# Attention scores from two fp32r parts instead of three bf16 parts, two batches side by side in the rows

**Profiler page.** One profiled execution on the slowest core, in us unless ns is written; L12 is line 12 of the kernel. 1 busy time (PEld: TensorE's weight loads), 2 busy tenths in 40 slices (PEclk: granted clock), 3 DMA queues, 4 the chain that ended last, 5 costly groups with the idle time before them and its releaser, 6 DMA issues.

```text
span 1009.0 us, 22160 instructions
## 1 busy us (share of the span) xinstructions
PE 899.0 (89%) x7874; PEld 693.5 (69%) x7874; DVE 823.0 (82%) x1453; ACT 721.9 (72%) x1283; POOL 709.2 (70%) x486
## 2 busy tenths in 40 slices
PE   1567899999999999999999999999999999999986
PEld 0233577777777777777777777777777777777776
DVE  5788678888988888888888888988888889887624
ACT  1245677877777778777877787778777877776763
POOL 4455677777787777778777777787777777873353
PEclk9998899999999999999999999999999999999998
DMA  4668877666766766667677766776776567656120
GB/s 143 83 96 112 116 116 116 100 112 103 127 115 110 118 107 105 112 106 127 111 111 119 109 101 109 114 123 110 113 124 94 109 101 127 119 87 100 45 51 21
DMA packets 168540, 106.52 MB, mean 106 GB/s; under 512 B 25584, under 2 KB 159984, under 8 KB 168432
## 3 DMA queue, kind: packets, MB, share of 16 engines
q1 hardware_dynamic: 168432, 105.12, 63.4%
HBM read 36.11 MB, written 8.91 MB: 45 GB/s over the span
## 4 chain that ended last, share of the span: by engine, by line
DVE 29%; PE 27%; DMA 15%; SPq 10%; issue 9%; POOL 6%; ACT 5%; ACTq 0%; DVEq 0%; POOLq 0%
DVE cnt L653 12%; DMA stack<-parts 10%; DVE mx L692 10%; SPq L337 7%; PE y_bank L907 5%; PE u_bank L869 5%; PE score L854 5%; PE max L842 3%; PE ga L810 2%; DMA stack<-mparts 2%; POOL qk L296 2%; POOL hid_lo L423 2%; DVE st L626 2%; PE ga L777 2%; PE gb L777 2%
## 5 line engine op out<-in xcount | busy, mean ns | idle before, releaser
L568 ACT ACTIVATE probs<-score 128x512 f32<-128x512 f32 x512 | 289.7, 594 | 104.4 <-PE score L854 104.4
L692 DVE TENSOR_REDUCE mx<-max 128x2 f32<-128x512 f32 x512 | 331.4, 681 | 35.6 <-PE max L842 34.0
L423 POOL TENSOR_TENSOR hid_lo<-hidden,hid_hi 128x512 fp32r<-128x512 f32 x128 | 201.9, 1578 | 157.3 <-ACT hid_hi L496 156.7
L842 PE MATMUL max<-stack 96*128 96x256 bf16 x1024 | 198.5, 282 | 35.9 <-DVE mx L692 25.5
L854 PE MATMUL score<-stack 99*128 99x256 bf16 x1024 | 177.2, 276 | 3.6 <-DMA stack<-mparts 3.1
L907 PE MATMUL y_bank<-wproj_hi,hid_hi 128*128 128x256 f32 x512 | 168.7, 329 | 0.0
L705 DVE TENSOR_TENSOR turned<-qk,sin_sb 32x1024 f32<-32x1024 f32 x64 | 95.2, 1488 | 70.1 <-ACT qk L514 69.0
L842 PEld LDWEIGHTS max<-stack 96*128 96x128 bf16 x1024 | 74.9, 99 | 102.3 <-DVE mx L692 53.4
L653 DVE SCALAR_TENSOR_TENSOR cnt<-y_sb,cnt 128x512 f32<-128x512 f32 x128 | 143.0, 1117 | 0.5
L907 PE MATMUL y_bank<-wproj_hi,hid_lo 128*128 128x256 f32 x512 | 142.9, 279 | 0.0
L907 PE MATMUL y_bank<-wproj_lo,hid_hi 128*128 128x256 f32 x512 | 142.6, 279 | 0.0
(11 more groups left out here) (92 smaller groups left out, 1929.9 us busy)
## 6 DMA issues: line engine op xcount, KB each, us to landing
stack<-parts SPq DMA_DIRECT2D x384, 128.0 KB, 4.8
xa<-in_x SPq DMA_DIRECT2D x32, 256.0 KB, 6.0
ca<-in_ctx SPq DMA_DIRECT2D x32, 256.0 KB, 5.8
xr<-in_x SPq DMA_DIRECT2D x32, 256.0 KB, 3.0
oc<-usb SPq DMA_DIRECT2D x128, 64.0 KB, 2.4
rec<-scratch SPq DMA_DIRECT2D x128, 64.0 KB, 2.2
out<-fo SPq DMA_DIRECT2D x32, 256.0 KB, 2.3
sums<-usb SPq DMA_DIRECT2D x128, 4.0 KB, 4.0
```

The lines of the kernel that those rows point to most:

```text
L423: nc.gpsimd.tensor_tensor(hid_lo[:, f, :, :], hid[f % 2], hid_hi[:, f, :, :].bitcast(F32), ALU.subtract).then_inc(lo_done, 1)
L568: nc.scalar.activation(probs[:, n % 8, :, :], score_bank[n % 2][:, :].rearrange("p (n t) -> p n t", n=2), ACT.Exp, scale=1.0 / D ** 0.5).t ...
L692: nc.vector.tensor_reduce(mx[u.par][:, :, n // H, n % H], max_bank[n % 2][:, :].rearrange("p (n t) -> p n t", n=2), AX.X, ALU.max, negate= ...
L842: last = nc.tensor.matmul(max_bank[n % 2][:, half * T:(half + 1) * T], q[0:KROWS, half * 128:half * 128 + 128], k[0:KROWS, :], start=True, ...
```

**Old kernel.**

| | before |
|---|---|
| median of 3 runs | 1010.38 us |
| the profiled execution's own time | 1010.83 us |
| its span in the profile | 1009.0 us |
| PE busy | 899.0 us (89%), 7874 matmuls |
| PE weight loads busy | 693.5 us (69%) |
| DVE busy | 823.0 us (82%) |
| ACT busy | 721.9 us (72%) |
| POOL busy | 709.2 us (70%) |
| DMA queue of the kernel | 105.12 MB, 168432 packets, 63.4% of 16 engines' span |
| granted TensorE clock | 0.992 |

**Computes.**

```python
q, k, v = Wq @ ln(x) + bq, Wk @ ctx + bk, Wv @ ctx + bv      # per batch, 128 x 256
q, k = rope(split_heads(q)), rope(split_heads(k))            # 8 heads, 16 channels
p = softmax(q @ k.T / sqrt(16))                              # per batch and head, 256 x 256
x = x + tanh(g_xattn) * (Wo @ merge(p @ v) + bo)
h = square(relu(ln(x) @ W_fc.T))                             # hidden size 1024
y = h @ W_proj.T
x = x + tanh(g_ffn) * spike_count(y, steps=5) / 5
```

**Patch.** q and k are split into two fp32r parts (high and low), and three products of them are stacked: 48 rows for a batch. Batch 0 takes rows 0 to 63 and batch 1 rows 64 to 127 of the same stack tile. The maxima are split in two rows, not three. Max and score are made for a pair, both batches of a head: four matmuls into two neighbouring banks, then one reduction or one exp of 1024 columns. There is one such pair of banks for the maxima and one for the scores, so the matmuls of a pair wait for the reader of the pair before. One copy on ACT (part2) and one subtraction on POOL (rest1) are gone. The output order of the products with v follows, and the table of slots is another one throughout.

```diff
-Q_PARTS = (0, 0, 0, 1, 1, 2)
-K_PARTS = (0, 1, 2, 0, 1, 0)
-KROWS = 6 * D
+Q_PARTS = (0, 0, 1)
+K_PARTS = (0, 1, 0)
+KROWS = 3 * D
+MROWS = 2
+HALF = 64
...
-    "max": [9, 12, 18, 24, 28, 33, 39, 48, 52, 54, 54, 57, 58, 61, 62, 65], "turn_max": [66],
-    "score": [12, 15, 18, 18, 26, 28, 37, 51, 52, 56, 63, 64, 67, 67, 70, 71],
-    "v_product": [41, 66, 72, 80], "wo": [67], "turn": [40], "fc": [52, 53, 56, 60],
-    "proj": [61, 68, 69, 75, 84, 85, 95, 104], "q_out": [3], "k_out": [1], "part1": [13],
...
-    "exp": [8, 8, 10, 10, 11, 14, 25, 29, 34, 48, 55, 55, 59, 60, 67, 70], "u_out": [58, 73],
...
-    "take_max": [6, 7, 7, 8, 8, 14, 16, 27, 28, 34, 37, 46, 49, 52, 53, 54], "max_parts": [56],
...
+    "q": [21], "k": [18], "v": [33], "max": [27, 41, 50, 58, 61, 65, 71, 72], "turn_max": [74],
+    "score": [25, 32, 39, 47, 54, 58, 63, 65], "v_product": [46, 57, 71, 81], "wo": [79],
+    "turn": [47], "fc": [58, 64, 68, 73], "proj": [73, 82, 82, 88, 90, 98, 112, 118], "q_out": [8],
...
+    "exp": [10, 17, 19, 19, 22, 30, 33, 56], "u_out": [42, 67], "attn": [65], "xh": [21],
...
+    "turned": [7, 20], "take_max": [20, 23, 30, 37, 38, 45, 45, 51], "max_parts": [55],
...
-        parts = sb("parts", [128, 6, W], BF16)
-        stack = two("stack", [128, NB, H, 2, T], BF16)
+        parts = sb("parts", [128, 4, W], F32R)
+        stack = two("stack", [128, H, 2, T], F32R)
...
-        score_bank = [bank("score0"), bank("score1")]
-        max_bank = [bank("max0"), bank("max1")]
+        score_banks, max_banks = (ctx.enter_context(nc.psum_tensor(n, [128, NB, 512], F32))
+                                  for n in ("score_banks", "max_banks"))
...
-        def first_rest(eng, arith, u):
-            wait(eng, p1_done, u.count(1, 1))
-            arith.tensor_tensor(qk[u.par][:, :, :], qk[u.par][:, :, :], parts[:, 0:6:3, :],
-                                ALU.subtract).then_inc(r1_done, 1)
-
-        def last_part(eng, arith, u):
-            wait(eng, p2_done, u.count(1, 1))
-            arith.tensor_tensor(parts[:, 2:6:3, :], qk[u.par][:, :, :], parts[:, 1:6:3, :],
-                                ALU.subtract).then_inc(p3_done, 1)
+        def low_qk(eng, arith, u):
+            wait(eng, hi_qk_done, u.count(1, 1))
+            arith.tensor_tensor(parts[:, 1:4:2, :], qk[u.par][:, :, :], parts[:, 0:4:2, :].bitcast(F32),
+                                ALU.subtract).then_inc(lo_qk_done, 1)
...
                 for n, (qp, kp) in enumerate(zip(Q_PARTS, K_PARTS)):
-                    sp.dma_start(stack[u.par][D * n:D * n + D, b, :, :, :],
-                                 parts[:, qp:kp + 4:3 + kp - qp, cols]).then_inc(stacked[u.par][b], 16)
+                    row = HALF * b + D * n
+                    sp.dma_start(stack[u.par][row:row + D, :, :, :].bitcast(F32),
+                                 parts[:, qp:kp + 3:2 + kp - qp, cols].bitcast(F32)
+                                 ).then_inc(stacked[u.par], 16)
...
                             nc.scalar.activation(
-                                probs[:, n % 8, :, :],
-                                score_bank[n % 2][:, :].rearrange("p (n t) -> p n t", n=2),
+                                probs[:, 2 * (h % 4):2 * (h % 4) + 2, :, :],
+                                score_banks[:, :, :].rearrange("p b (n t) -> p b n t", n=2),
                                 ACT.Exp, scale=1.0 / D ** 0.5).then_inc(exp_done, 1)
...
-                nc.vector.tensor_copy(mparts[:, 0, :], m).then_inc(m1_done, 1)
-                wait(dve, m1_done, u.count(1, 1))
-                nc.vector.tensor_tensor(mrest[:, :], m, mparts[:, 0, :], ALU.subtract
-                                        ).then_inc(mr_done, 1)
-                wait(dve, mr_done, u.count(1, 1))
-                nc.vector.tensor_copy(mparts[:, 1, :], mrest[:, :]).then_inc(m2_done, 1)
-                wait(dve, m2_done, u.count(1, 1))
-                nc.vector.tensor_tensor(mparts[:, 2, :], mrest[:, :], mparts[:, 1, :],
-                                        ALU.subtract).then_inc(m3_done, 1)
+                nc.vector.tensor_copy(mparts[:, 0, :], m).then_inc(m_hi_done, 1)
+                wait(dve, m_hi_done, u.count(1, 1))
+                nc.vector.tensor_tensor(mparts[:, 1, :], m, mparts[:, 0, :].bitcast(F32), ALU.subtract
+                                        ).then_inc(m_lo_done, 1)
...
-                            wait(dve, max_mm, u.count(ITEMS, n + 1))
+                            wait(dve, max_mm, u.count(PAIRS, h + 1))
                             nc.vector.tensor_reduce(
-                                mx[u.par][:, :, n // H, n % H],
-                                max_bank[n % 2][:, :].rearrange("p (n t) -> p n t", n=2),
+                                mx[u.par][:, :, :, h],
+                                max_banks[:, :, :].rearrange("p b (n t) -> p n b t", n=2),
                                 AX.X, ALU.max, negate=True).then_inc(max_done, 1)
...
-            def score_item(u, n):
-                b, h = n // H, n % H
-                q, k = stack[u.par][:, b, h, 0, :], stack[u.par][:, b, h, 1, :]
-                if n == 0:
-                    wait(pe, m_stacked[u.par], u.pair_count(48, 48))
-                wait(pe, exp_done, u.count(ITEMS, n - 1))
+            def score_pair(u, h):
+
+                q, k = stack[u.par][:, h, 0, :], stack[u.par][:, h, 1, :]
+                if h == 0:
+                    wait(pe, m_stacked[u.par], u.pair_count(64, 64))
+                wait(pe, exp_done, u.count(PAIRS, h))
                 for half in range(2):
-                    last = nc.tensor.matmul(score_bank[n % 2][:, half * T:(half + 1) * T],
-                                            k[0:KROWS + 3, half * 128:half * 128 + 128],
-                                            q[0:KROWS + 3, :], start=True, stop=True)
+                    for b in range(NB):
+                        rows = slice(HALF * b, HALF * b + KROWS + MROWS)
+                        last = nc.tensor.matmul(score_banks[:, b, half * T:(half + 1) * T],
+                                                k[rows, half * 128:half * 128 + 128], q[rows, :],
+                                                start=True, stop=True)
                 last.then_inc(score_mm, 1)
```

More of the change, by code:

```diff
@@ L98, in pair_count @@
     def pair_count(self, per, plus):
-        n = per * self.r + (per * (self.k // 2) + plus)
-        return n
+        return per * (self.k // 2) + plus
 def wait(eng, sem, value):
[L106 to L119, removed]
+    if value > 0:
+        eng.wait_ge(sem, value)
@@ L142 @@
+    "load_x": [13], "load_ctx": [18], "load_residual": [6], "stack": [31, 46], "stack_max": [47],
+    "move_sums": [8], "move_v": [30], "put_sums": [23], "spread_sums": [31], "store": [61],
+    "high_qk": [29], "low_qk": [25],
 }
@@ L262, in iterations @@
         def iterations(eng, body, once=lambda i: None):
[L266 to L270, removed]
+            for i in range(-LEAD, UNITS + LAG):
+                body(lambda ahead: Unit(i + ahead))
                 once(i)
[L272 to L275, removed]
         def vector_splits(u):
-            return u.fixed and u.number() == 0
+            return u.k == 0
         def scale_qk(eng, arith, u):
@@ L342, in body @@
                     if u := due(at, s, 3, "load_x"):
-                        wait_apart(sp, xn_done, u.count(1, -1), s_w)
-                        sp.dma_start(xa[u.par][:, :, :], x_u[u.number()]).then_inc(x_in[u.par], 16)
+                        wait(sp, xn_done, u.count(1, -1))
+                        sp.dma_start(xa[u.par][:, :, :], x_u[u.k]).then_inc(x_in[u.par], 16)
                     if u := due(at, s, 3, "load_ctx"):
-                        wait_apart(sp, v_mm, u.count(1, -1), s_w)
@@ L347, in body @@
-                        sp.dma_start(ca[u.par][:, :, :], c_u[u.number()]).then_inc(c_in[u.par], 16)
+                        wait(sp, v_mm, u.count(1, -1))
+                        sp.dma_start(ca[u.par][:, :, :], c_u[u.k]).then_inc(c_in[u.par], 16)
                     if u := due(at, s, 0, "load_residual"):
-                        wait_apart(sp, x2_done, u.count(1, -1), s_w)
-                        sp.dma_start(xr[u.par][:, :, :], x_u[u.number()]).then_inc(xr_in[u.par], 16)
+                        wait(sp, x2_done, u.count(1, -1))
@@ L357, in body @@
                                          ).then_inc(sums_in, 16)
                     if u := due(at, s, -1, "move_v"):
[L359 to L364, removed]
+                        wait(sp, u_out, u.count(2, 2))
@@ L365, in body @@
+                        wait(sp, on_done, u.count(1, 0))
+                        for odd in range(2):
+                            for b in range(NB):
+                                j = NB * odd + b
+                                sp.dma_start(oc[HALF * odd:HALF * odd + HALF, b * T:(b + 1) * T],
+                                             usb[32 * j:32 * j + D, :, :]).then_inc(oc_in, 16)
```

(161 more changed lines are left out.)

104 lines of the change are left out of this document (48 added, 56 removed).

**After the run.** The kernel now needs 16.9% more time.

The median is 1182.07 us (4 runs, 1178.59 to 1183.8) against 1009.99 us before; the ratio is 1.1695, 95% interval 1.166 to 1.173. I had forecast 960 us.

What follows compares the result with a forecast made beforehand. Bound: DVE, with PE and DVE waiting on one another. 1.8 us less DVE work a unit became 2.1 us of period, minus 0.6 for hand-offs: 1.5 us, times 32, 48 off 1010; forecast 960 us, 80% range 918 to 1005.

Steps and rivals of the forecast that it cites:

- The stack moves the same bytes in half as many, larger pieces.: Transfers of q and k parts into the stacked rows: same bytes, fewer and larger pieces; no time given in the sum.
- The strongest way to the other side: Single buffers put a full turn into the period, 0.2 us on each of 16 hand-offs: about 1060 us; slower, chance 0.11.
- The orders in which I saw PE work between pairs: Other PE work of 1 to 3 us between most pairs hides the wait for the single buffer's reader.
- some 0.6: Net cost per unit of the new hand-offs between PE and the readers of the single buffers, 0.6 us.
- PE has room, and the true limit is DVE.: Steady stretch: PE's 94.2 of 100 us includes drains; the limit is DVE plus mutual PE and DVE waits.
- the 0.28 us bookings that overlap: PE matmuls start 0.12 us apart while each is booked 0.28 us, read as PE having room.
- The saving on DVE: Sixteen maxima become eight of twice the width: 10.9 us a unit become 9.8, 1.1 less.
- The size of the underlying gain: Net saving per unit of 1.5 us, times 32 units 48 us off 1010.
- up to 3.8 us of PE if the two row halves ran side by side: Max and score matmuls on PE: row halves side by side would save up to 3.8 us a unit.

**Why the prediction was wrong.**

**The main cause.** The changed kernel takes 1182.1 us because PE waits in every unit for a DMA. The big move of q and k parts into the stacked rows (1.5 MB) now goes out in one piece and fills all 16 DMA engines for 13 us at 115 GB/s; the four small transfers of the row maxima, which the unit's first score needs, come 7 us later and land only when the big move is through. PE sat idle 157.1 us for them, 4.9 us a unit, and then ran some 5.7 us at half clock, by estimate 2.8 us more. With a third of the big move's transfers left out, and nothing else of the running kernel changed, it took 979.1 us: 203 us less, and 31 us less than the kernel before. Putting the small transfers late in the old kernel, behind the second half of its big move, made that kernel 1295.8 us with 250.2 us of the same wait; there they were also issued 7.6 us later.

**Why the old kernel did not have it.** It moved the same 1.5 MB, but in two pieces of 0.75 MB: its stacked tile kept the two batches apart, and the first batch's half was sent once the first eight scores had been made. In one stretch its halves went out at 501.2 and 512.95 us and the maxima's rows at 509.97, between them (the kernel before, SyncE's issues):

```profile
501.24 3.94 SPq L337 DMA_DIRECT2D stack<-parts  x6
509.97 1.85 SPq L386 DMA_DIRECT2D stack<-mparts  x3
...
512.95 3.97 SPq L337 DMA_DIRECT2D stack<-parts  x6
```

With both batches of a head in one matmul pair, no half is free before the last score: in the changed kernel the last score ended at 525.1 us and all six transfers were issued from 525.22 on. The trace shows also that the parts to be moved were ready only at 523.0 us, so an earlier release alone could have won 2.1 us there. A third stacked tile, with which the move would not have to wait for the last score, wasn't tried.

**"The stack moves the same bytes in half as many, larger pieces."** This is the step that failed. I took equal bytes for equal cost and gave the transfers no term in the sum. The bytes were equal and the rate near it (118 GB/s before, from 504 to 508 us), but what had changed was when they could start and what they shut out. The term was not nothing but 6.7 us a unit: with a third of the move left out a unit took 27.3 us and not 34.0. The evidence was in the kernels (the wait for the scores of half a unit became one for all of them) and in the table of slots: the small transfers stood between the halves before (slots 60, 61 and 68), and behind both of them after (31 and 46, then 47). Nor was the move cheap before: `stack<-parts` held 10% of the chain that ended last.

**The strongest way to the other side.** I named the single pair of banks, with 1060 us (0.2 us on 16 hand-offs is 102 us in 32 units, less the 48 saved). The side was right and the mechanism wrong: with items and alternating banks put back into the changed kernel it took 1184.2 us, no better. With the third product left out, pairs took 1014.7 and items 1029.5 us, most of it from one half-clock stretch and not from each unit. The orders in which I saw PE work between pairs did hide the hand-offs: PE waited only 23.2 us in all for maxima, 0.7 us a unit, where I had put some 0.6.

**"PE has room, and the true limit is DVE."** Wrong as well. In the kernel at 979.1 us PE is booked 97.3% and DVE waits 140.6 us for it, at 78%. I had taken it from the 0.28 us bookings that overlap that PE had room, without adding up the starts. Counted by starts in the trace before, a unit's 96 matmuls of the feed-forward part are 11 us, the 64 for max and score 7, the 64 with v 4, and the 22 others some 4: about 26 of 29.0 us. The saving on DVE was over-sized too: the maxima's booked time fell from 331.4 to 311.9 us, 0.6 us a unit, and not 1.1.

**The size of the underlying gain was near, for another reason.** I forecast 1.5 us a unit, from DVE. From 200 to 800 us the kernel before ran 848 matmuls in 100 us, 29.0 us a unit; the changed one 724, 34.0 us; the one with a third of the move left out 900, 27.3 us. That is 1.7 us a unit under the old kernel. It comes from PE, not DVE. Counted by starts from 400 to 800 us, short waits included, the 64 matmuls of max and score took 8.3 us of a unit before and 5.7 us in the kernel with a third of the move left out, and all the others together 1.0 us more. The prediction had named this (up to 3.8 us of PE if the two row halves ran side by side) and left it out of its sum. Of 32 times 1.7, 54 us, 31 reached the end: the first matmul of the last product starts at 136 us and not at 129, and the rest went in the start and the end of the run. In the changed kernel it starts at 154 us.

**The clock.** Nothing in the prediction allowed for it. Between the waits the granted clock is 1.00; after 4.9 us of idle PE it is 0.50 for some 5.7 us, and in each 100 us from 200 to 1100 us its mean is 0.90. The Trainium skill, page "TensorE: Matmul & The Clock Gate", section "What's actually happening", gives the idle array half rate and the busy one the full 2.4 GHz; by that rule, the trace agrees, with 0.50 behind the 4.7 us wait and 1.00 again after some 5.7 us of work. So each wait of 4.9 us cost, by estimate, 2.8 us on top of its length.

**What to carry to other kernels.**

Treat a large on-chip move as an occupation of all DMA engines for bytes divided by the rate the trace shows, and ask what small, urgent transfer falls into it; equal bytes in one piece are not equal to two pieces with a gap. When two work items are joined in one tile, look first at which buffer is now released later, and at everything that waits for that release. Before a limit is named, add up the starts of an engine's instructions in a unit, not the overlapping durations.

**What the hardware showed that I had not expected.**

A queue of its own did not let small transfers through. Issued by ACT from 535.64 to 538.24 us while SyncE's queue held the engines at 112.8% (over 100% as packets overlap in the record), none of the 64 packets of the maxima's rows ran before 541.6 us, and the kernel took 1190.6 us. The Trainium skill, page "DMA: Bandwidth & Descriptors", section "Queues, rings and completion order", says that each DMA engine takes turns between the queues it has work for, packet by packet. Those packets should then have gone through within the big move; the trace differs, and the measurement decides. Why they waited stays open.

The rate of the move did not depend on the size of its packets: 1.27 MB in 1308 packets ran at 115 GB/s in the changed kernel, and the bf16 parts, with half the bytes a packet, had run 0.47 MB in 946 packets at 118 GB/s, while loads and stores right behind the move ran at over 300 GB/s. The Trainium skill, page "SBUF — State Buffer", section "Door 1: The DMA port swizzle", ties the rate to how many ports the partitions reach, and has 104 GB/s for partitions 0 to 15. Each transfer of the move writes 16 rows, and by that rule the trace agrees, with 115 GB/s, a little above. Spreading the move over more rows at a time was not tried.

Row halves side by side sped up the matmuls only in part, and not for every height: a max and a score in a row, eight matmuls, took 0.67 us at 48 and 50 rows and 0.87 us at 32 and 34 rows, while the full-height bf16 ones took 0.81. At both heights the two batches' matmuls start 3 to 4 ns apart; what differs is the gap to the next two, 0.12 us within the score at 50 rows and 0.22 us at 34. Nothing here tells why.
